# A two-step top-p graph layer: logits of step 0 in four PSUM banks, two chunks a take, and the next tile's first pass ahead of the flag's read

## The diff under test

Four PSUM banks become two tiles of two banks each, `wide`. Step 0 takes its logits two chunks at a time from them, so four takes a tile in place of seven; step 1 keeps its seven takes from the halves of the first of them, and its turned blocks go to the halves of the second. PE makes the first four chunks of a tile's logits two groups earlier. The first light pass of tile i+1, with the sum and the goal that it needs, goes between the making of tile i's flag and the read of it; so `t` and `goal` get a second column. Taking Z moves from behind the third light pass to the head of the search, and the low part of the first piece of the weights, which stood behind the first pass, now comes right after it. In all passes, step 1's too, the small update of `t` becomes a tensor_scalar with two column operands.

The diff (left out: the same columns handed on as `par`, `t_of` and `goal_of` in the other functions, and the rest of step 1):

```diff
         flag_i = sb("flag_i", [P, 1], i32)
         names = ["neg_max", "goal", "lo", "hi", "t", "mass", "mass_hi", "up", "far", "v_star", "v_more",
                  "mass_gt", "reach", "bad", "quota", "below", "gap", "kept", "row_sum", "row_scale",
-                 "eps", "tmp", "tmp2", "hidden", "share", "m"]
+                 "eps", "tmp", "tmp2", "hidden", "share", "m", "t1", "goal1"]
         assert len(names) <= 28
         col = {n: cols[:, i:i + 1] for i, n in enumerate(names)}
+        t_of, goal_of = [[col[a], col[a + "1"]] for a in ("t", "goal")]
         nb = [cols[:, 28 + i:29 + i] for i in range(2)]
         S = [cols[:, 30 + i:31 + i] for i in range(2)]
         rinv = [cols[:, 32 + i:33 + i] for i in range(2)]
...
         stage.append((xT, qf, qk, qk_parts))
         OWN = 2
 
-        pL = [ps(f"pL{i}", [P, CHUNK]) for i in range(2)]
-        pT = [ps(f"pT{i}", [P, GB, P]) for i in range(2)]
+
+        wide = [ps(f"wide{i}", [P, 2 * CHUNK]) for i in range(2)]
+        pL = [wide[0][:, i * CHUNK:(i + 1) * CHUNK] for i in range(2)]
+        pT = [wide[1][:, i * CHUNK:(i + 1) * CHUNK].rearrange("p (b c) -> p b c", c=P) for i in range(2)]
         pR, pA, pZ = ps("pR", [P, D]), ps("pA", [P, D]), ps("pZ", [P, D])
         pX = ps("pX", [P, DC, P])
         stage_ps = [pX, pR[:, :].rearrange("p (c a) -> p c a", c=DC), pX]
...
             for slot in range(RING):
                 eng.wait_ge(landed[slot], landed_by(slot, c))
 
+        def logits_by(s, i):
+
+            return PAIRS_L * (i + 1) if s == 0 else PAIRS_L * T + NCH * (i + 1)
+
         def adj_parts(n):
 
             return 1 + NG * n if n < T - 1 else 1 + NG * (n - 1) + NG * (len(TAIL_PARTS) + 1)
...
 
             def load_q(s, i):
                 if s * T + i >= 2:
-                    sp.wait_ge(logits_made, (s * T + i - 1) * NCH)
+                    sp.wait_ge(logits_made, logits_by(s, i - 2) if i >= 2 else logits_by(0, T - 2 + i))
                 sp.dma_start(qs[i % 2][:, :, :].rearrange("r a c -> r (a c)"), q_dram[s, i, :, :]).then_inc(q_in[i % 2], 16)
 
             def load_z(s, n):
...
                 nc.vector.tensor_scalar(XN[i % 2][:, :], xi, 0.0, FS, ALU.max, ALU.mult).then_inc(h_made, 1)
 
             def take_logits(s, i):
-                g, e, par = s * T + i, E[s][i % len(E[s])], i % 2
+                e, par = E[s][i % len(E[s])], i % 2
                 if s == 0 and i >= 2:
                     wait_landed(dve, last_of("A", i - 2))
                 if s == 1 and i < 3:
                     wait_landed(dve, C0 - 1)
                 if s == 1 and i >= 3:
                     dve.wait_ge(turned, (i - 2) * NG)
-                for c in range(NCH):
-                    w = min(CHUNK, N - c * CHUNK)
-                    dve.wait_ge(logits_made, g * NCH + c + 1)
-                    nc.vector.tensor_scalar(e[:, c * CHUNK:c * CHUNK + w], pL[(g + c) % 2][:, 0:w], 1.0, None,
-                                            ALU.mult, ALU.max, accum_out=mx8[:, c:c + 1]).then_inc(logits_taken, 1)
-                dve.drain()
-                nc.vector.tensor_reduce(col["neg_max"], mx8, AX.X, ALU.max)
+                done = logits_by(s, i - 1)
+                if s == 0:
+                    for k in range(PAIRS_L):
+                        a, b = 2 * k * CHUNK, min(N, 2 * (k + 1) * CHUNK)
+                        dve.wait_ge(logits_made, done + k + 1)
+                        nc.vector.tensor_scalar(e[:, a:b], wide[k % 2][:, 0:b - a], 1.0, None,
+                                                ALU.mult, ALU.max, accum_out=mx8[:, k:k + 1]).then_inc(logits_taken, 1)
+                else:
+                    for c in range(NCH):
+                        w = min(CHUNK, N - c * CHUNK)
+                        dve.wait_ge(logits_made, done + c + 1)
+                        nc.vector.tensor_scalar(e[:, c * CHUNK:c * CHUNK + w], pL[(i + c) % 2][:, 0:w], 1.0, None,
+                                                ALU.mult, ALU.max, accum_out=mx8[:, c:c + 1]).then_inc(logits_taken, 1)
+                dve.drain()
+                nc.vector.tensor_reduce(col["neg_max"], mx8[:, 0:PAIRS_L] if s == 0 else mx8, AX.X, ALU.max)
                 if s == 1:
                     nc.vector.memset(minus_t[par], -BOTTOM * ratio(0))
                 dve.drain()
                 nc.vector.tensor_scalar(nb[par], col["neg_max"], -1.0 / FS ** 2, math.log(RSC), ALU.mult, ALU.add).then_inc(max_made, 1)
 
-            def light_pass(e, k):
-                c, step_up = col, ratio(k + 1)
-                nc.vector.scalar_tensor_tensor(out=choice[:, 0:N], in0=e, scalar=c["t"], in1=e,
+            def light_pass(e, k, par):
+                c, step_up, t = col, ratio(k + 1), t_of[par]
+                nc.vector.scalar_tensor_tensor(out=choice[:, 0:N], in0=e, scalar=t, in1=e,
                                                op0=ALU.is_gt, op1=ALU.mult, accum_out=c["mass"])
                 dve.drain()
-                nc.vector.tensor_scalar(c["up"], c["mass"], c["goal"], step_up - 1 / step_up, ALU.is_ge, ALU.mult)
-                dve.drain()
-                nc.vector.scalar_tensor_tensor(out=c["t"], in0=c["up"], scalar=1 / step_up, in1=c["t"], op0=ALU.add, op1=ALU.mult)
-                dve.drain()
-
...
 
             def set_goal(i):
                 dve.drain()
-                nc.vector.tensor_scalar(col["goal"], S[i % 2], P_TOP, None, ALU.mult)
-                dve.drain()
-
-            def set_hi(s):
-                nc.vector.tensor_scalar(col["hi"], col["t"], ratio(PASSES[s]) * (1 + 1e-6), None, ALU.mult)
+                nc.vector.tensor_scalar(goal_of[i % 2], S[i % 2], P_TOP, None, ALU.mult)
+                dve.drain()
+
+            def set_hi(s, par):
+                nc.vector.tensor_scalar(col["hi"], t_of[par], ratio(PASSES[s]) * (1 + 1e-6), None, ALU.mult)
                 dve.drain()
 
             def take_Z(s, n):
...
                 if k != 1:
                     low.then_inc(lo_rows, 1)
 
+            def start0(i):
+
+                begin(0, i)
+                nc.vector.memset(t_of[i % 2], BOTTOM * ratio(0))
+                set_goal(i)
+                light_pass(E[0][i % 2][:, 0:N], 0, i % 2)
+
             def search0(i, z_of=None, logits_of=None):
-                e, c = E[0][i % 2][:, 0:N], col
-                begin(0, i)
-                nc.vector.memset(c["t"], BOTTOM * ratio(0))
-                set_goal(i)
-                for k in range(PASSES[0]):
-                    light_pass(e, k)
-                    if k == 0 and i >= 1:
-                        lo_of_weights(i - 1, 0)
+                e, c, par = E[0][i % 2][:, 0:N], col, i % 2
+                if z_of is not None:
+                    take_Z(0, z_of)
+                if i >= 1:
+                    lo_of_weights(i - 1, 0)
+                for k in range(1, PASSES[0]):
+                    light_pass(e, k, par)
                     if k == 1 and i >= 1:
                         lo_of_weights(i - 1, 1)
                         lo_of_weights(i - 1, 2)
-                    if k == 2 and z_of is not None:
-                        take_Z(0, z_of)
-                set_hi(0)
-                window(e, i % 2)
+                set_hi(0, par)
+                window(e, par)
                 if logits_of is not None:
                     take_logits(0, logits_of)
-                threshold()
+                threshold(par)
                 flag_plain()
                 if i >= 2:
                     dve.wait_ge(xnA_made, i - 1)
-                with dve.If(any_flag() != 0):
-                    count_equals(e)
+
+                def next_tile():
+                    if i + 1 < T:
+                        start0(i + 1)
+
+                with dve.If(any_flag((i + 1, next_tile)) != 0):
+                    count_equals(e, par)
                     with dve.If(any_flag() != 0):
-                        narrow_or_all(e, i % 2, 0)
+                        narrow_or_all(e, par, 0)
                     with dve.Else():
                         dve.drain()
-                    flag_kept(e)
+                    flag_kept(e, par)
                     dve.drain()
                     nc.vector.tensor_tensor(e, choice[:, 0:N], e, ALU.mult)
                     dve.drain()
...
                     nc.vector.scalar_tensor_tensor(out=e, in0=e, scalar=c["v_star"], in1=e, op0=ALU.is_ge, op1=ALU.mult,
                                                    accum_out=c["kept"])
                     dve.drain()
-                nc.vector.reciprocal(rinv[i % 2], c["kept"]).then_inc(mask_made, 1)
+                nc.vector.reciprocal(rinv[par], c["kept"]).then_inc(mask_made, 1)
 
...
 
             take_logits(0, 0)
             take_logits(0, 1)
+            start0(0)
             search0(0)
             for m in range(1, T):
                 search0(m, m - 2 if m >= 2 else None, m + 1 if m + 1 < T else None)
...
                 query_key(i % 2)
                 query2(i, i % 2)
 
```

(111 more changed lines are left out.)

## What the kernel has to compute

```python
def _adj_from_feats(Xa, W1, W2, W3):
    Q = Xa @ W1
    K = Xa @ W3
    logits = Q @ W2 @ K.T / TAU
    n = logits.shape[1]
    order = jnp.argsort(-logits, axis=1)
    vals = jnp.take_along_axis(logits, order, axis=1)
    probs = jax.nn.softmax(vals, axis=1)
    csum = jnp.cumsum(probs, axis=1)
    k_i = jnp.sum(csum < P_TOP, axis=1) + 1
    keep = jnp.arange(n)[None, :] < k_i[:, None]
    ...
    return jax.nn.softmax(masked, axis=1)
...
S = S + jnp.eye(n, dtype=X.dtype)
R = S / jnp.clip(S.sum(axis=1, keepdims=True), 1e-12)
for s in range(STEPS):
    A = _adj_from_feats(Xa, W1, W2, W3)
    Xf = R @ Xf
    Xa = A @ Xa
    Z = Z + (Xf @ U1s[s] + Xa @ U2s[s])
Y = X + Z
```

## The kernel as it stood

| what | value |
|---|---|
| median of three runs | 3283.69 us |
| the profiled execution: its own time, its span | 3288.68 us, 3286.9 us |
| busy over the span: PE, VectorE, ScalarE, GpSimd | 82%, 80%, 59%, 46% |
| busy from 800 to 1600 us: PE | 721.92 of 800 us |
| busy from 800 to 1600 us: VectorE | 673.20 of 800 us |
| from one tile to the next in step 0: line 944 on VectorE starts at | 855.49 us and 909.54 us |
| from 800 to 1600 us, idle ahead of the mask's operation (line 1145) | 55.2 us over 15 tiles |
| the same, PE ahead of the logits' weights, released by a take | 47.0 us, 75 times |
| the same, PE ahead of the products of A, released by a turned group | 42.0 us, 17 times |

### Its profile

One profiled execution on the slowest core, in us unless ns is written; L12 is line 12 of the kernel. 1 busy time (PEld: TensorE's weight loads), 2 busy tenths in 40 slices (PEclk: granted clock), 3 DMA queues, 4 the chain that ended last, 5 costly groups with the idle time before them and its releaser, 6 DMA issues. The chain is left out here.

```text
span 3286.9 us, 41225 instructions
## 1 busy us (share of the span) xinstructions
PE 2699.0 (82%) x11934; PEld 1277.8 (39%) x11934; DVE 2640.1 (80%) x5234; ACT 1955.5 (59%) x2893; POOL 1497.1 (46%) x1359
## 2 busy tenths in 40 slices
PE   4449897489898989898673849999999999999997
PEld 3314343234343444343331324444444444444443
DVE  5478889888888888888828888888888888888881
ACT  4424342234343434343226849999999999999961
POOL 3425554254555554455310115454545455555554
PEclk9779999799999999999887879999999999999998
DMA  5335664366665666666352102222222222222222
GB/s 191 99 82 136 143 148 121 72 144 146 143 154 137 151 138 152 138 151 138 95 152 104 46 28 81 90 83 90 83 90 83 90 83 92 82 93 83 89 85 74
DMA packets 536966, 359.95 MB, mean 110 GB/s; under 512 B 395854, under 2 KB 419022, under 8 KB 536523
## 3 DMA queue, kind: packets, MB, share of 16 engines
q1 hardware_dynamic: 536650, 356.59, 41.2%
HBM read 188.61 MB, written 79.23 MB: 81 GB/s over the span
## 5 line engine op out<-in xcount | busy, mean ns | idle before, releaser
L1284 PE MATMUL pA<-XA,ring 128*128 128x512 f16 x1352 | 522.3, 386 | 250.0 <-DMA ring<-E 190.9
L910 DVE SCALAR_TENSOR_TENSOR masked<-E,cols 128x3327 bf16<-128x3327 f32 x166 | 619.7, 3733 | 18.0 <-POOL E L560 7.0
L1285 PE MATMUL pA<-XA,ring 128*128 128x512 f16 x1352 | 521.7, 386 | 0.0
L1286 PE MATMUL pA<-XA,ring 128*128 128x512 f16 x1352 | 521.7, 386 | 0.0
L1221 PE MATMUL pZ<-U,xT 128*128 128x512 f32 x832 | 392.1, 616 | 40.0 <-DVEq L1098 36.3
L506 POOL TENSOR_TENSOR AD<-AD 128x512 f16<-128x512 f32 x156 | 226.3, 1451 | 341.9 <-ACT AD L698 341.9
L560 POOL TENSOR_TENSOR E<-masked,E 128x512 f32<-128x512 bf16 (+1 forms) x126 | 133.3, 1098 | 523.3 <-DVEq L1182 523.3
L1260 PE MATMUL pL<-K,qs 128*128 128x512 bf16 (+1 forms) x1092 | 265.0, 378 | 119.2 <-DVE E L899 75.6
L1284 PEld LDWEIGHTS pA<-XA,ring 128*128 128x128 f16 x1352 | 133.9, 99 | 431.0 <-issue 178.8
L899 DVE TENSOR_SCALAR_CACHE_REDUCE E<-pL 128x512 f32<-128x512 f32 (+1 forms) x308 | 192.3, 653 | 112.8 <-PE pL L1260 105.3
L1284 PE MATMUL pR<-XA,ring 128*128 128x512 f16 x676 | 257.9, 381 | 15.5 <-DMA ring<-AD 15.3
(11 more groups left out here) (210 smaller groups left out, 5454.7 us busy)
## 6 DMA issues: line engine op xcount, KB each, us to landing
U<-in_L_gnn_U_dram SPq DMA_DIRECT2D x54, 1024.0 KB, 5.4
rt_dram<-ring SPq DMA_DIRECT2D x156, 256.0 KB, 2.7
U<-rt_dram SPq DMA_DIRECT2D x156, 256.0 KB, 2.7
AD<-in_adj_dram SPq DMA_DIRECT2D x144, 256.0 KB
zt<-h_plus_z SPq DMA_DIRECT2D x52, 256.0 KB, 3.1
h_plus_z<-XN SPq DMA_DIRECT2D x26, 256.0 KB, 2.3
xa_next<-xah SPq DMA_DIRECT2D x26, 256.0 KB, 2.4
h_plus_z<-zt SPq DMA_DIRECT2D x26, 256.0 KB, 2.3
```

The source lines that it names most:

```text
L910: nc.vector.scalar_tensor_tensor(out=choice[:, 0:N], in0=e, scalar=c["t"], in1=e, op0=ALU.is_gt, op1=ALU.mult, accum_out=c["mass"])
L1284: nc.tensor.matmul(acc[:, :], whi, xhi, start=(b == 0), stop=False)
L1285: nc.tensor.matmul(acc[:, :], whi, xlo, start=False, stop=False)
L1286: last = nc.tensor.matmul(acc[:, :], wlo, xhi, start=False, stop=(b == T - 1))
```

## On the chip

The edit hardly moved the run time (+0.28%).

The changed kernel takes 3298.26 us, the median of 16 runs, against 3286.67 us for the kernel before in as many: a ratio of 1.0028, with a 95% interval of 1.0015 to 1.0040. (The ratio is that of the means, which lie 9 us apart; the medians lie 12 us apart.) It is a little slower, by 0.3%, where the forecast was 0.7%.

A forecast was written before the change was run, and what follows sets the result against it. VectorE's round in step 0 was taken to set the pace: -0.6 (takes) + 1.5 (exponentials) + 0.8 (high part) = +1.7 us a tile, taken as +1 over 24 tiles, about +22 us: 3306 us, range 3228 to 3336.

The forecast's parts named there:

- That the read would stay: Step 0, flag's read ahead of the mask: the last drain holds it until the pass is over, so the 3.50 us stay.
- a way to the other side: Sequencer runs ahead of the drains: 3.50 us goes, tile gains 1.8 to 2.5 us; faster by over 0.2%: chance 0.42.
- The waits for the exponentials (1.5 us): Moved first pass needs the next tile's exponentials: about 1.5 us of waiting that the mask used to cover.
- for the high part (0.8 us): First low part, right behind the mask, needs ScalarE's 1.48 us copy, with only take_Z's 0.7 us between: about 0.8 us.
- Four takes for seven (-0.6 us): VectorE's takes of the logits in step 0: fewer, wider takes and the waits between save some 0.6 us a tile.
- the sum of +1.7 us a tile, trimmed to +1: VectorE's round in step 0: -0.6 + 1.5 + 0.8 = +1.7 us a tile, taken as +1 over 24 tiles, about +22 us.
- PE's sooner weights: PE gets its weights sooner after the mask and may give some time back; hence +1 us taken, not +1.7.
- Take_Z ahead of the passes: Head of the search: frees the first product into pZ, which is PE's wait, not VectorE's; no size given.
- the question about the drain: Whether the drain ahead of the flag's load holds it until the pass ends (3.50 us stays) or the sequencer runs ahead.

## Looking back

### Why the forecast had the direction and missed the size

**The main cause of the measured outcome.** The change was to hide the read of the flag under the next tile's first pass, and it hid nothing: a drain stands behind the pass, and VectorE's sequencer does not read the register until the drain is over. The gap ahead of the mask is 3.72 us a tile after the change and was 3.68 before. With the small updates of the pass, and with them the drains, put behind the branch, the gap fell to 1.1 us and the kernel took 0.9901 of the time of before; with a single drain put back it rose to 3.5 us and the ratio to 1.0037. For the pass that was moved, VectorE pays in two new waits, 1.37 us a tile for the next tile's exponentials and 0.92 us for ScalarE's high part of the mask. What the four takes, the changed update of `t` and the quieter surroundings gave back covers nearly all of that, and the kernel ends 0.28% slower.

**That the read would stay** was forecast from the drain, as the likelier of two cases, with a way to the other side priced at 3237 us. It stayed, to within 0.05 us a tile. This step of the mechanism was right.

**The waits for the exponentials (1.5 us) and for the high part (0.8 us)** were forecast from the flag's time and the ends of ScalarE's operations. They measured 1.37 and 0.92 us. The first was on the path: with the two halves of the exponential put together on ScalarE the kernel fell to 0.9944.

**Four takes for seven (-0.6 us)** was too small a term. The changed kernel with the pass back in its old place took 0.9931 of the time before, and 53.64 us a tile for 54.52: -0.9 us. The takes' own time is 0.48 us less (four of 1.022 us for seven of 0.653), their waits for PE 0.26 us less (9.3 us over 15 tiles for 13.2), and the update of `t`, which as a tensor_scalar takes 0.214 us for 0.286, four times a tile, gives 0.29 us; some 0.6 us more comes from operations that lose less beside GpSimd (the mask's takes 3.91 us for 4.14), and against this stands a gap ahead of the mask that is 0.56 us longer there. I had counted 0.6 for the first two and nothing for the third. In the changed kernel itself the first two come to 0.87 us, as the waits for PE fall by 0.39.

**The term that was missing** is what VectorE loses beside GpSimd. Moving the mask moved it out of the way: its operation takes 3.69 us after the change and took 4.14 before, the sum of the two halves 0.16 for 0.75, the four passes 3.68 each for 3.77; the sum for the window went the other way, 0.90 for 0.46. Together that is -0.9 us a tile. The groups from 800 to 1600 us (busy us, mean ns of one, idle time ahead), before:

```profile
L910 DVE SCALAR_TENSOR_TENSOR masked<-E,cols 128x3327 bf16<-128x3327 f32 x59 | 222.2, 3766 | 2.8
...
L1145 DVE SCALAR_TENSOR_TENSOR E<-E,cols 128x3327 f32<-128x3327 f32 x15 | 62.2, 4144 | 55.2 <-issue 55.2
...
L1082 DVE TENSOR_TENSOR cols<-more_cols 128x1 f32<-128x1 f32 x15 | 11.2, 746 | 0.0
...
L944 DVE TENSOR_TENSOR cols<-cols 128x1 f32<-128x1 f32 x15 | 6.9, 463 | 0.0
```

and after:

```profile
L926 DVE SCALAR_TENSOR_TENSOR masked<-E,cols 128x3327 bf16<-128x3327 f32 x58 | 213.6, 3682 | 2.3
...
L1170 DVE SCALAR_TENSOR_TENSOR E<-E,cols 128x3327 f32<-128x3327 f32 x15 | 55.3, 3689 | 55.8 <-issue 55.8
L960 DVE TENSOR_TENSOR cols<-cols 128x1 f32<-128x1 f32 x15 | 13.5, 899 | 0.0
...
L1098 DVE TENSOR_TENSOR cols<-more_cols 128x1 f32<-128x1 f32 x15 | 2.4, 160 | 20.5 <-ACT E L658 20.5
```

The traces tie these lengths to GpSimd. In step 0 before the change, the 47 passes that start while a GpSimd operation runs take 3.84 us on average, and the other 53 take 3.67 to 3.69; the sum of the two halves takes 0.77 us in the 23 tiles in which GpSimd runs and 0.14 in the one in which it does not; the old update of `t` takes 0.37 us against 0.16. The mask's operation is shown further down.

VectorE's account of a tile then closes: +1.37 and +0.92 for the waits, +0.04 for the read of the flag, -0.39 for the takes' waits on PE, -0.48 for the takes, -0.29 for the updates, -0.94 beside GpSimd, in all +0.2 us. The subtraction behind the window's first maxima (line 950, 966 after) fell from 0.40 to 0.22 us as well, which brings it to 0.0, and that is what the two profiled executions show, both at 54.52 us a tile. The 9 us between the means would be 0.4 us on each of 25 tiles; no trace shows in which part of the kernel they lie.

**The step that failed** is therefore the sum of +1.7 us a tile, trimmed to +1. It had no term for what VectorE loses beside GpSimd, -0.94 us as measured, and none for the changed update, -0.29 us, without a reason given for either, and it had the takes at -0.6 us for -0.87. The two waits and the read came within 0.15 us of their terms each. PE's sooner weights, which were the reason given for trimming, were worth nothing that was seen: PE's idle time ahead of the turned weights rose, from 42.0 to 56.5 us over these tiles. The trimming was in the right direction for a reason that did not hold. That the sign came out as forecast is in part luck: the terms that the sum lacked come to -1.2 us of its +1.7. The forecast of 0.7% was more than twice the 0.28% measured. Two slips are small beside this: 24 tiles of 1 us are 24 us and not 22, and the tile of 54.05 us was one pair of tiles, where the average is 54.52.

**TensorE's granted clock** does not set the tile's time. From 656 to 1600 us it was 0.98 of full speed before the change and 0.95 after. But it was 0.95 too in the kernel with the small updates behind the branch, whose tile takes 53.11 us, and 0.96 with the one drain put back, whose tile takes 54.76 us.

**Take_Z ahead of the passes** was expected to take a wait from PE and nothing from VectorE. PE's idle time ahead of the products into pZ went from 40.0 to 3.6 us over the whole execution, and the kernel is no faster; the move was not tried by itself.

The time lay within the stated range, whose width came from the question about the drain, a question of 3.5 us a tile.

### What to carry to other kernels

To hide a register read and a branch under work, look at what stands last in that work, not at how long it is: one drain between the work and the read gave the whole latency back here (a gap of 3.5 us for 1.1). Put the long operation last, without a drain, and the small ones that depend on it behind the branch. And when work is moved forward into a gap, list what it reads: the gap of before may have been what covered the production of its inputs, as here the mask covered the exponentials.

### What the runs showed of the hardware

The mask's operation, whose two inputs both lie in SBUF, and GpSimd's subtractions do not run side by side: the one that comes second waits for the other, and its record is longer. Before the change, GpSimd around the mask of two tiles (start, length, instruction):

```profile
872.20 1.16 POOL L506 TENSOR_TENSOR AD<-AD 128x512 f16<-128x512 f32 x1 [2.30 <-ACT AD L698]
873.31 4.54 POOL L514 TENSOR_TENSOR xah<-XN,xah 128x512 f16<-128x512 f32 x1
...
1139.00 1.16 POOL L506 TENSOR_TENSOR AD<-AD 128x512 f16<-128x512 f32 x1 [6.57 <-ACT AD L698]
1142.46 3.79 POOL L506 TENSOR_TENSOR AD<-AD 128x512 f16<-128x512 f32 x1 [2.30 <-ACT AD L698]
```

The mask's operation of the first tile starts at 872.56 us, inside the 1.16 us of GpSimd's first operation, and takes 4.27 us; that of the second starts at 1141.55, with GpSimd idle, and takes 3.68. In turn GpSimd's operation that starts inside the mask's, at 1142.46, takes 3.79 us for the usual 1.16, and ends at 1146.25, 1.0 us after the mask's (1145.23). It is so in all of step 0 before the change: in the 16 tiles in which a GpSimd operation runs when the mask's starts, the mask's is longer than 3.68 us by what is left of the other, less 0.2 us (0.12 us longer with 0.32 left, 0.94 with 1.13 left). After the change the long comparison (877.31 us, 3.69 long) does the same to GpSimd:

```profile
874.73 1.16 POOL L514 TENSOR_TENSOR AD<-AD 128x512 f16<-128x512 f32 x1 [6.01 <-ACT AD L706]
878.18 3.83 POOL L514 TENSOR_TENSOR AD<-AD 128x512 f16<-128x512 f32 x1 [2.30 <-ACT AD L706]
```

GPSIMD Engine Reference of the Trainium skill, section "1. Specifications", says that GpSimd's interfaces to SBUF are shared with VectorE, with contention for VectorE instructions that have two inputs in SBUF; these rows agree, with 0.6 us more on VectorE's side where its operation comes second (872.56 us), and 2.6 us more on GpSimd's where GpSimd's does (1142.46 us).

From the last small update to the mask, the read of the flag and the branch behind it take 3.84 us on average over the 23 tiles of the changed kernel that take the short side, and between 1.25 and 4.5 us. No run tells the read from the branch, and what makes the time vary is open. A part of it, 1.1 us, stays visible even under a comparison of 3.69 us with no drain behind it, while in step 1 a comparison of the same length leaves 0.24 us. The comparison of step 0 writes an accumulator, and its read is an instruction of its own behind it, which step 1's has not; whether that is the reason was not tried.
